# The first layer's per-batch products on two 64-row tiles of TensorE's array

## What was changed

Each pair's 128x128 block-diagonal moving operand becomes two 64x64 ones, one on rows 0 to 63 and one on rows 64 to 127, and each product becomes two, of 64 rows by 128 columns of the array, with 64 moving columns each. mixw shrinks to 64 columns and is no longer zeroed. The two row tiles of a product write the same PSUM bank, so they are put in different rounds: in a round the upper tile writes one bank and the lower tile another, and a round waits (mix_round) until the round that wrote its banks before is done. Four rounds cover the four banks; the first two inform mix_round, the last two mix_done, by 2 each.

```diff
--- before.py
+++ after.py
@@ -69,6 +69,9 @@
     SP_MIX, ACT_MIX = (0, 2, 4, 6), (1, 3, 5, 7)
     WARM = 12
     MIX_BANKS = (2, 3, 0, 1)
+
+    MIX_ROUNDS = ((0, 1), (2, 3), (1, 0), (3, 2))
+    FIRST_ROUNDS = PAIRS * len(MIX_ROUNDS) - 2
     XA_BANK, H_BANKS = 2, (3, 0, 1, 3)
     FFN_BANKS = (2, 3, 0, 1)
 
@@ -95,7 +98,7 @@
         w_stage = sb("w_stage", [P, KD, D], F32)
 
         xr = sb("xr", [P, PAIRS, D], F32)
-        mixw = sb("mixw", [P, PAIRS, P], F32)
+        mixw = sb("mixw", [P, PAIRS, C], F32)
         y_hi = sb("y_hi", [P, KD, TOK], F32R)
         y_lo = sb("y_lo", [P, KD, TOK], F32R)
         gated = sb("gated", [P, 2, TOK], F32)
@@ -185,6 +188,7 @@
         stored = [sem(f"stored{m}") for m in range(KD)]
 
         mix_done = sem("mix_done")
+        mix_round = sem("mix_round")
         gate_done = sem("gate_done")
         up_done = sem("up_done")
         down_tile = sem("down_tile")
@@ -207,7 +211,6 @@
         silu_ready = sem("silu_ready")
         w_hi_done = sem("w_hi_done")
 
-        mixw_zero = sem("mixw_zero")
         mask_step = sem("mask_step")
         inexact_done = sem("inexact_done")
         tested = sem("tested")
@@ -284,7 +287,7 @@
 
             w = eng.value_load(mix_i[0:1, bass.ds(c * NB + j, 1)], min_val=0, max_val=N_MIX - 1)
             half = slice(C * (j % 2), C * (j % 2) + C)
-            eng.dma_start(mixw[half, j // 2, half],
+            eng.dma_start(mixw[half, j // 2, :],
                           mix_w[bass.ds(w, 1)].rearrange("a c d -> (a c) d")).then_inc(mixw_in[j // 2], 16)
 
         def a_cols(s, k):
@@ -366,7 +369,6 @@
             sp.dma_start(mix_i[:], mix_idx_dram).then_inc(mix_idx_in, 16)
             load_first_rows(0)
             sp.wait_ge(mix_idx_in, 16)
-            sp.wait_ge(mixw_zero, 1)
             for pair in range(PAIRS):
                 load_mix_weight(sp, 0, SP_MIX[pair])
                 if pair + 1 < PAIRS:
@@ -423,36 +425,51 @@
 
         @block.tensor
         def _(pe):
-            def mix_product(psum, t, pair):
-
-                return pe.matmul(psum[t][:, pair * P:(pair + 1) * P], xr[:, pair, t * P:(t + 1) * P],
-                                 mixw[:, pair, :], start=True, stop=True)
+            def mix_products(psum, n, pair):
+
+                for j, t in enumerate(MIX_ROUNDS[n]):
+                    rows = slice(j * C, (j + 1) * C)
+                    mm = pe.matmul(psum[t][:, pair * P + j * C:pair * P + (j + 1) * C],
+                                   xr[rows, pair, t * P:(t + 1) * P], mixw[rows, pair, :], start=True, stop=True)
+                return mm
 
             def first_mix():
 
                 for pair in range(PAIRS):
                     pe.wait_ge(xr_first[pair], 16)
                     pe.wait_ge(mixw_in[pair], 2 * 16)
-                    for t in range(KD):
-                        mm = mix_product(acc, t, pair)
-                        if pair == PAIRS - 1:
-                            mm.then_inc(mix_done, 1)
+                    for n in range(len(MIX_ROUNDS)):
+                        if pair or n > 1:
+                            pe.wait_ge(mix_round, pair * len(MIX_ROUNDS) + n - 1)
+                        mm = mix_products(acc, n, pair)
+                        if pair == PAIRS - 1 and n > 1:
+                            mm.then_inc(mix_done, 2)
+                        else:
+                            mm.then_inc(mix_round, 1)
+
+
+            def rounds(c, n):
+                return FIRST_ROUNDS + (c - 1) * 2 + n
 
             def mix(c):
 
                 pe.wait_ge(xr_in, c * 16)
                 for pair in range(PAIRS):
                     pe.wait_ge(mixw_in[pair], (c + 1) * 2 * 16)
-                for t in range(KD):
-                    if t == 0:
+                for n in range(len(MIX_ROUNDS)):
+                    if n == 0:
                         pe.wait_ge(hid_done, c * TILES - 1)
-                    if t == 2:
+                    if n == 1:
                         pe.wait_ge(silu_done, c * TILES)
-                    if t == 3:
                         pe.wait_ge(hid_done, c * TILES)
+                    if n > 1:
+                        pe.wait_ge(mix_round, rounds(c, n - 1))
                     for pair in range(PAIRS):
-                        mm = mix_product(mix_psum, t, pair)
-                    mm.then_inc(mix_done, 1)
+                        mm = mix_products(mix_psum, n, pair)
+                    if n > 1:
+                        mm.then_inc(mix_done, 2)
+                    else:
+                        mm.then_inc(mix_round, 1)
 
             def split_products(psum, lhs, hi, lo, exact, first, last):
 
@@ -824,7 +841,6 @@
             act.wait_ge(warm_zero, 1)
             act.activation(silu_warm[:], silu_warm[:], ACT.Silu).then_inc(silu_ready, 1)
             act.wait_ge(mix_idx_in, 16)
-            act.wait_ge(mixw_zero, 1)
             for j in ACT_MIX:
                 load_mix_weight(act, 0, j)
             keep_tile(0)
@@ -1061,8 +1077,6 @@
                 dve.memset(ones[:], 1.0).then_inc(const_done, 1)
                 dve.memset(rounder[:], ROUND).then_inc(const_done, 1)
                 dve.wait_ge(const_done, 4)
-
-            dve.memset(mixw[:], 0.0).then_inc(mixw_zero, 1)
 
             test_tile(0)
             y_low(0, acc)
```

## The program it belongs to

```python
# layer 0: a 64x64 weight chosen for each batch, then a gated FFN with ternary weights
w = L0_cond_weights[itok_B_1_198]                 # (64, 64, 64)
y = einsum('bct,bcd->bdt', x, w)                  # the products that are changed
g = einsum('th,ih->ti', y, gate_w) * gate_s       # 512 -> 1408
u = einsum('th,ih->ti', y, up_w) * up_s
x = x + einsum('ti,hi->th', silu(g) * u, down_w) * down_s
# layer 1: a linear layer with a rank-16 adapter per batch, then a quantised linear layer
h = einsum('btd,od->bto', x, W) + adapter(x)
x = x + einsum('bsi,oi->bso', absmax_round(h), ternary(weight)) + bias
```

## Where the time went without the edit

| | |
|---|---|
| time, median of 3 runs | 676.76 us (676.51 to 676.97) |
| profiled execution, its own time | 677.02 us |
| its span in the trace | 675.2 us |
| PE busy | 663.3 us (98%) |
| PEld (weight loads, overlap PE) | 544.1 us (81%) |
| DVE busy | 372.9 us (55%) |
| ACT busy | 206.8 us (31%) |
| share of PE in the chain that ended last | 96% |
| L428 (the per-batch products) in that chain | 4% |
| granted TensorE clock | 0.999 of full |

### Its profile

How to read it: one execution, slowest core, us unless ns; L and a number is a source line. 1 busy time by engine, 2 the same in 40 slices (tenths; PEclk the granted TensorE clock), 3 DMA queues, 4 the chain that set the end, 5 groups by cost and what they waited for, 6 DMA issues and landing times.

```text
span 675.2 us, 9680 instructions
## 1 busy us (share of the span) xinstructions
PE 663.3 (98%) x3212; PEld 544.1 (81%) x3212; DVE 372.9 (55%) x484; ACT 206.8 (31%) x319; POOL 21.1 (3%) x35
## 2 busy tenths in 40 slices
PE   7999999999999999999999999999999999999996
PEld 4888888788887888878888788887888788887885
DVE  4887736826277261863628535375543845257366
ACT  4663332124221242213422124221332124322251
POOL 2100001000010000100001000000001000010000
PEclk9999999999999999999999999999999999999999
DMA  7785433422034120450105401153101430024202
GB/s 259 239 302 166 75 83 48 93 79 72 0 58 112 48 70 0 70 145 3 70 6 76 136 23 47 16 77 124 65 5 29 64 124 1 0 44 82 94 3 62
DMA packets 94412, 51.82 MB, mean 77 GB/s; under 512 B 75282, under 2 KB 78370, under 8 KB 94130
## 3 DMA queue, kind: packets, MB, share of 16 engines
q1 hardware_dynamic: 93826, 50.55, 29.1%
q10 hardware_dynamic: 464, 0.85, 0.4%
q0 software_dynamic: 96, 0.05, 0.1%
HBM read 41.73 MB, written 9.70 MB: 76 GB/s over the span
## 4 chain that ended last, share of the span: by engine, by line
PE 96%; DVE 1%; SPq 1%; issue 1%; DMA 0%; ACT 0%; POOL 0%; DVEq 0%
PE bank L462 47%; PE acc L462 24%; PE bank L511 4%; PE bank L512 4%; PE bank L513 4%; PE bank L428 4%; PE bank L551 4%; PE bank L523 2%; PE bank L543 1%; PE bank L542 1%; PE bank L691 1%; PE acc L691 0%; DVE y_lo L883 0%; SPq L285 0%; DMA mixw<-mix_w 0%
## 5 line engine op out<-in xcount | busy, mean ns | idle before, releaser
L462 PE MATMUL bank<-y_hi,ffn 128*128 128x512 f32 x696 | 272.5, 392 | 2.1 <-POOL flags L1159 1.3
L462 PE MATMUL bank<-y_lo,ffn 128*128 128x512 f32 x696 | 271.0, 389 | 0.0
L462 PEld LDWEIGHTS bank<-y_hi,ffn 128*128 128x128 f32 x696 | 130.7, 188 | 30.8 <-issue 3.4
L462 PEld LDWEIGHTS bank<-y_lo,ffn 128*128 128x128 f32 x696 | 130.7, 188 | 26.9
L462 PE MATMUL acc<-hid_hi,ffn 128*128 128x512 f32 x352 | 137.6, 391 | 0.0
L462 PE MATMUL acc<-hid_lo,ffn 128*128 128x512 f32 x352 | 137.0, 389 | 0.0
L892 DVE SCALAR_TENSOR_TENSOR hid<-bank,vecs,gated 128x512 f32<-128x512 f32 x88 | 65.1, 740 | 93.6 <-PE bank L462 93.6
L790 ACT ACTIVATE hid_hi<-hid 128x512 fp32r<-128x512 f32 x88 | 55.6, 632 | 182.9 <-DVE hid L892 161.9
L781 ACT ACTIVATE gated<-bank,vecs 128x512 f32<-128x512 f32 x88 | 60.5, 687 | 133.0 <-PE bank L462 133.0
L898 DVE TENSOR_TENSOR hid_lo<-hid,hid_hi 128x512 fp32r<-128x512 f32 x88 | 60.9, 692 | 66.8 <-ACT hid_hi L790 66.8
L462 PEld LDWEIGHTS acc<-hid_hi,ffn 128*128 128x128 f32 x352 | 66.1, 188 | 13.5
(11 more groups left out here) (139 smaller groups left out, 542.8 us busy)
## 6 DMA issues: line engine op xcount, KB each, us to landing
xc<-x_cols SPq DMA_DIRECT2D x32, 256.0 KB, 3.7
b_own<-b_split SPq DMA_DIRECT2D x128, 64.0 KB, 2.2
out<-xc SPq DMA_DIRECT2D x32, 256.0 KB, 2.1
xr<-x_rows SPq DMA_DIRECT2D x7, 1024.0 KB, 5.1
a_own<-a_split SPq DMA_DIRECT2D x64, 64.0 KB, 2.4
xc<-ffn_w SPq DMA_DIRECT2D x4, 768.0 KB, 5.1
w_stage<-ffn_w SPq DMA_DIRECT2D x3, 768.0 KB, 5.6
h<-ffn_w SPq DMA_DIRECT2D x3, 768.0 KB, 6.0
```

The costliest lines, as they stand in the source:

```text
L462: mm = pe.matmul(psum, lhs[k][exact], part if exact else part.bitcast(F32), start=first and k == 0 and part is hi[k], stop=last and k == n ...
```

## Forecast, written ahead of the run

The prediction took TensorE to bound the kernel where the change acts, with doubled loads mostly queueing. It summed 676.8 + 21 (queued loads) + 1 (start) to 698.5 us as written, range 677 to 703.

## On the chip

The edit cost 0.78% of the run time.

| | before | after |
|---|---|---|
| time, median of 4 runs | 676.63 us (676.38 to 676.97) | 682.22 us (680.80 to 682.59) |
| ratio, 95% interval | | 1.0078 (1.0061 to 1.0096) |
| profiled execution: time, span | 677.02, 675.2 us | 680.80, 678.9 us |
| mean granted clock of the runs | 0.999 (the profiled one) | 0.998, 0.994, 0.993, 0.995 |

The change costs 5.6 us, 0.8%, which within 2% counts as the same time.

The account below looks back on a forecast made before the run.

Parts of the forecast that it names:

- TensorE bounds the stage, and gains and losses count seven times: Chunk batch stage: waits are 96% PE, 32 passes run without a gap at 0.109 us; ScalarE and VectorE have room.
- The load sets the pass, so halving the streamed columns gains nothing by itself: Batch stage: a 128-column load lasts as long as the old pass, 0.11 us; loads double from 32 to 64 per chunk.
- Mostly queued loads, +21 us: Batch stages of seven chunks: loads of the two halves mostly queue, a little under the full price; taken as likeliest.
- The price given for queueing (+24 us): Batch stages: if all loads queue, 64 x 0.11 = 7.0 us in place of 3.5, +3.5 us by seven chunks.
- 0.1 to 0.4 us a chunk for the change of shape and the rounds: Batch stage with fully overlapping loads: array shape change and waits between rounds remain, one to three passes of 0.11 us.
- +0.5 to 1 us at the start: Kernel start: a bank is complete only in the third of four rounds; y_hi, y_lo and first tiles follow it.
- Overlapping loads give 679 to 680: Rival case for the batch stages: loads of the two halves overlap, the stage stays near 3.5 us, kernel 679 to 680.
- The strongest way to the other side, a load of 64 rows at half the price,: Batch stage: 64-row loads overlap and cost half of 0.11 us, 7 x 1.7 us less, 665 us; faster 0.12.

## Review

### Why the prediction was wrong

**The main cause.** A forecast of +22 us met a measured +5.6 us (676.6 to 682.2) because the loads of the two 64-row tiles run side by side: 64 of them take 3.65 us where 32 took 3.76, and the stretch between the stage's ends is 0.001 us longer. The largest single cost that remains is that TensorE changes the array's shape twice in every chunk, while the work between takes as long as before. A passage into and out of the two 64-row tiles costs 0.345 us, seven times 2.4 us. With chunks 1 to 7 alone on row tiles the kernel took 680.4 us, and each stage shows just those 0.345 us. With one more round trip in each of these stages a stage grew by 0.51 us more, 0.22 of it for the two passes inside, 0.28 for the switch. In the profiled execution 0.4 us more come from a bank of chunk 0 that is complete later, and some 0.7 us net from waits for instructions. The rest of the 5.6 us, some 1.9, is not in these traces. Half clock at the start may be part of it (it cost 1.2 us where chunk 0 alone was on row tiles), but that is not shown for the changed kernel.

**TensorE bounds the stage, and gains and losses count seven times.** Right. The span grew by the sum of what TensorE lost; ScalarE and VectorE, which now get their first two banks only after three of four rounds, are done with chunk 1 at 76.7 us, before the next gate product at 78.48.

**The load sets the pass, so halving the streamed columns gains nothing by itself.** Right. With the same halves on all 128 rows the step stayed at 0.111 us and the kernel took 704.3 us in its one run, 25.0 of the added 27.7 us in the seven stages. The changed kernel's bf16 products, each with a 128-column load too, step at 0.056 us, so 0.111 us is no floor of every load with its product either. That leaves the float32 load, by exclusion, for no run loads fewer columns. The Trainium skill's page "TensorE: Matmul & The Clock Gate", section "LDWEIGHTS (loading the stationary operand)", says that a load's time goes by its columns and not its rows, at P/1.2 ns for P columns. For 128 that is an estimate of 107 ns; the measured float32 steps of 0.111 us, with 64 rows or 128, agree, and the bf16 steps of 0.056 us do not.

**Mostly queued loads, +21 us.** This is the step that failed. The prediction took the loads of the two halves to follow one another, 64 steps of 0.11 us in place of 32. It had priced both cases, and no row of the kernel before could decide between them, since all loads there use the whole array. The loads of the two halves start 7 ns apart: 64 take 3.65 us, and the stage between its ends is longer by 0.001 us. The term of +21 us measured nothing for the loads, and +2.4 us with the two ends. (The sum as written, 676.8 + 21 + 1, is 698.8 and not 698.5; nothing hangs on it.) The price given for queueing (+24 us) was sound where loads do queue: +25.0 us. The Trainium skill's page "TensorEngine Tiling (Array Packing)", section "Key Properties", states that different tiles can load and multiply in parallel, and that a change of tiling mode drains TensorE. The traces fit both: 7 ns between the halves' loads, 0.345 us for the two changes.

**0.1 to 0.4 us a chunk for the change of shape and the rounds.** The two together were right in size, 0.345 us, but all of it is the change of shape. The rounds' waits cost nothing in the steady chunks, where pair follows pair every 0.111 us without a gap; each round waits only for the one before the last.

**+0.5 to 1 us at the start.** On the path it was 0.41 us, a little less. What was missed is the clock: with chunk 0 alone on row tiles the granted clock fell to half from 11.4 to 18.2 us, the next tile started 1.17 us later than in the changed kernel's trace, where the clock did not fall, and the kernel took 2.2 us more than before. The changed kernel's other three runs had mean clocks of 0.993 to 0.995 and took 1.1 to 1.8 us longer than the profiled one. That their clock fell at the same place is inferred. For it speaks that filling the start's idle stretches brought all runs to 0.997 or more. Against it as a cause of the time speak two things: the runs so filled were no faster (682.7 us), and the kernel before has runs at a mean of 0.995 that take only 676.8 to 677.2 us.

**Overlapping loads give 679 to 680.** The case that came, two to three us short (its own terms allow 678.0 to 680.6). The prediction had nothing for waits for instructions and nothing for the clock: waits of 1.2 us near the end in the changed kernel, of 1.6 us behind chunk 0 with the steady chunks alone. A program made longer without a single executed instruction more took 0.9 us longer. These waits may depend on where the program's blocks end, which was not varied by itself, and the split of the last 3 us differs from run to run and is not settled to better than about 1 us.

**The strongest way to the other side, a load of 64 rows at half the price,** did not occur: the step is 0.111 us for 64 rows as for 128. The prediction put 0.78 on a slower kernel and 0.10 on the same time, and the time came out the same within 2%.

### What to carry to other kernels

Row tiles let loads and streams run side by side; they do not make loads cheaper. Where the load of 128 float32 columns already sets the step, two tiles of half the rows only win back the loads that they added. Before a stage is moved to row tiles, ask which of load and stream sets its step, and price one change of shape in and one out (0.28 to 0.345 us here) against what the stage can save; short stages between full-array work pay it each time. On a kernel bound by TensorE, count the instructions that a change adds as well, and look for "issue" waits in the trace that move with them.

### What the runs showed of the hardware

Two 64-row tiles ran loads and products side by side, starts 7 ns apart, 0.111 us per pair of float32 passes with 128 loaded and 64 streamed columns each; on the whole array the same loads queued, 0.111 us each. Changing the array's shape holds back the next load, which otherwise starts beside the product ahead: 0.143 us in and 0.201 us out beside 512-column products, 0.28 us for both among short passes.

With chunk 0 alone on row tiles the clock fell to half for 6.8 us behind 5.05 busy us of 6.80. It stayed full behind 5.15 of 6.80 in the kernel before and behind 5.58 in the changed one, row tiles too. What brings it down here is not shown. A wait of 2.13 us in the last stage was followed, 0.8 us later, by 3.4 us at half clock, while waits of 1.22 us there and of 1.61 us behind chunk 0 were not followed by a fall.

The waits for instructions, so named by inference, stood at other places in each kernel. The kernel before had 0.28 and 0.60 us at 77 and 160 us. The same work in a longer program had 0.41 us at 159 and 0.61 us at 649 us, chunks 1 to 7 alone on row tiles 1.61 us at 78 us, and the changed kernel 1.22 us at 651 us.
